# Reordering VectorE's residual add, context copy, moments and picks in an attention turn, and moving two small steps to ScalarE and GpSimd

**Trace summary.** The page is one execution under the profiler, slowest core; times in us unless marked ns, Lnnn a source line. Parts: engine busy times, 40 slices in busy tenths (PEclk is TensorE's granted clock), DMA queues, the critical chain, the costliest instruction groups (busy, mean ns, idle before and its releaser), DMA issues. The chain is left out here.

```text
span 736.7 us, 18880 instructions
## 1 busy us (share of the span) xinstructions
PE 659.9 (90%) x5169; PEld 585.2 (79%) x5169; DVE 523.1 (71%) x1829; ACT 491.2 (67%) x1702; POOL 370.4 (50%) x418
## 2 busy tenths in 40 slices
PE   3999799999998789999898989989788999999764
PEld 3986699999996478887787878777468999999743
DVE  6588566666666577787878777878768677777553
ACT  4776566666665288887877878768645666666543
POOL 4200644444442656656887877573646444444500
PEclk9999899999998999999999999999979999999968
DMA  9940344544442311111222222120334644444199
GB/s 309 312 138 1 100 144 141 151 130 129 130 125 76 96 56 37 52 44 53 75 64 72 67 66 66 37 67 8 105 91 140 185 130 123 124 126 128 58 340 345
DMA packets 60424, 85.50 MB, mean 116 GB/s; under 512 B 10032, under 2 KB 46387, under 8 KB 60340
## 3 DMA queue, kind: packets, MB, share of 16 engines
q1 hardware_dynamic: 47332, 49.73, 22.0%
q0 software_dynamic: 13008, 34.69, 15.2%
HBM read 45.77 MB, written 37.44 MB: 113 GB/s over the span
## 5 line engine op out<-in xcount | busy, mean ns | idle before, releaser
L1811 PE MATMUL CC<-w_hi,turned_parts 128*128 x568 | 174.4, 349 | 1.0 <-DVE turned_parts L1336 1.0
L725 POOL DMA_INDIRECT shared<-h_rows,tok_i x71 | 69.7, 982 | 116.8 <-DVE tok_i L1243 42.7
L1811 PEld LDWEIGHTS CC<-w_hi,turned_parts 128*128 128x128 f32 x568 | 104.7, 191 | 1.5 <-issue 1.5
L742 POOL DMA_INDIRECT y_rows<-shared,y_dest x71 | 69.9, 985 | 70.6 <-DVE y_dest L1349 57.6
L818 ACT ACTIVATE shared<-CC 128x176 f32<-128x176 f32 x142 | 45.2, 318 | 75.4 <-PE CC L1811 75.4
L1811 PE MATMUL CC<-w_lo,turned_parts 128*128 x284 | 92.7, 327 | 0.0
L934 ACT ACTIVATE pr<-SS,nmax 128x128 f32<-128x128 f32 x256 | 90.5, 402 | 0.0
L1330 DVE TENSOR_TENSOR shared<-shared,CC 128x176 f32<-128x176 f32 x142 | 47.9, 337 | 48.8 <-ACT shared L818 46.0
L758 POOL TENSOR_TENSOR pr<-pr,prec 128x1024 f32<-128x1024 f32 x31 | 58.9, 1900 | 46.8 <-DVE prec L1572 46.3
L766 POOL DMA_INDIRECT yg<-y_rows,slot_i x64 | 62.7, 979 | 34.0 <-DMA y_rows<-shared 15.5
L789 POOL DMA_INDIRECT h_regions<-h_store,dest x64 | 64.1, 1002 | 30.9 <-issue 15.7
(11 more groups left out here) (376 smaller groups left out, 2086.1 us busy)
## 6 DMA issues: line engine op xcount, KB each, us to landing
yg<-h_regions SPq DMA_DIRECT2D x71, 129.0 KB
y_rows<-shared SPq DMA_DIRECT2D x71, 128.0 KB, 1.7
w_lo<-y_rows SPq DMA_DIRECT2D x9, 512.0 KB, 8.2
x_sb<-in_x_dram SPq DMA_DIRECT2D x8, 512.0 KB, 7.9
out_dram<-x_sb SPq DMA_DIRECT2D x16, 256.0 KB, 6.0
w_hi<-y_rows SPq DMA_DIRECT2D x7, 512.0 KB, 11.6
w_lo<-in_gupT_dram SPq DMA_DIRECT2D x2, 1408.0 KB, 12.3
shared<-tile_oh SPq DMA_DIRECT2D x32, 64.0 KB
```

Source lines behind the costliest of these rows:

```text
L725: pool.indirect_dma_start(out=rows[:, s % RING, 0:D], out_offset=None, in_=h_dram[:, :], in_offset=bass.IndirectOffsetOnAxis(ap=tok_i[:, s ...
L742: pool.indirect_dma_start(out=y_dram[0:TOPK * TOKENS, :], out_offset=bass.IndirectOffsetOnAxis(ap=y_dest[:, s:s + 1], axis=0), in_=y_sb[:, ...
L1811: i = pe.matmul(CC[:, 512 * (u % 2):512 * (u % 2) + GU], rows_part[:, u % 2, c * P:(c + 1) * P], weights, start=(n == 1), stop=(n == 3 * DC))
```

**Old kernel.**

- time, median of 3 runs: 738.67 us (738.51 to 739.96)
- the profiled execution: 738.54 us
- its span: 736.7 us
- busy: TensorE (matmul): 659.9 us, 90%
- busy: VectorE: 523.1 us, 71%
- busy: ScalarE: 491.2 us, 67%
- busy: GpSimd: 370.4 us, 50%
- stretch 300 to 350 us: TensorE, VectorE, ScalarE, GpSimd busy: 47.68, 38.74, 40.15, 32.33 us of 50
- context copy on VectorE (L1563): x31, mean 279 ns
- q and k copy on VectorE (L1503): x14, mean 424 ns
- root's last step on VectorE (L1520): x33, mean 161 ns

**Task.**

```python
def _layernorm(x, axis=-1, eps=1e-05):
    m = jnp.mean(x, axis=axis, keepdims=True)
    v = jnp.var(x, axis=axis, keepdims=True)
    return (x - m) / jnp.sqrt(v + eps)

# attention, x is (2, 2048, 256), blocks of 128 tokens, 8 heads of 64
xp = jnp.pad(x, ((0, 0), (2, 0), (0, 0)))
qkv = lax.conv_general_dilated(xp, conv_w, ...) + conv_b      # 3 taps, 256 -> 3*64
q, k, v = jnp.split(qkv, 3, axis=-1)
scores = causal softmax argument of (qb @ wq + bq) and (kb @ wk + bk), per block and head
ctx = jnp.einsum('bhqs,bshk->bqhk', softmax(scores), vh)
out = (einsum('bqhk,hko->bqo', ctx, wo) + bo) @ proj_w + proj_b

# mixture: h is the normed x
logits = h @ router_w.T            # top 2 of 8 experts, weights renormalised
y_e = (silu(h @ gate_e.T) * (h @ up_e.T)) @ down_e.T

x = x + 0.5 * ffn(_layernorm(x))
x = x + attn(_layernorm(x))
x = x + 0.5 * ffn(_layernorm(x))
```

**Modification.** In an attention turn, VectorE's residual add now comes ahead of picks and places, and the context copy stands between the residual add and its moments. The copy of q and k with its bias moves from VectorE to ScalarE, behind the copy of `vo`. GpSimd's two norms compute (x - mean) * rstd instead of x * rstd + shift, so VectorE's root omits the step that makes `shift`, except in the ramp and in the turns from TILES on, where ScalarE still uses it. Two waits guard `moments` against being overwritten.

```diff
--- before.py
+++ after.py
@@ -773,14 +773,14 @@
                         pool.wait_ge(t["xT"], b - 1)
                         if i == 0:
                             pool.wait_ge(t["normed"], 4)
-                        pool.tensor_scalar(ha[:, q, :], x_tile(b), arstd[:, 0:1], shift[:, 0:1], ALU.mult, ALU.add
-                                           ).then_inc(t["normed"], 1)
+                        pool.tensor_scalar(ha[:, q, :], x_tile(b), moments[:, (u - 1) % 2, 0, 0:1], arstd[:, 0:1],
+                                           ALU.subtract, ALU.mult).then_inc(t["normed"], 1)
                     if there(i - 3) and i < TILES:
                         b, q = i - 3, (u - 3) % GROUP
                         pool.wait_ge(t["rstd"], i - FIRST_RSTD + 1)
                         after(pool, t[f"sent{q}"], 32 * (b // GROUP))
-                        pool.tensor_scalar(hr[:, q, 0:D], x_tile(b), arstd[:, 1:2], shift[:, 1:2], ALU.mult, ALU.add
-                                           ).then_inc(t["routed"], 1)
+                        pool.tensor_scalar(hr[:, q, 0:D], x_tile(b), moments[:, (u - 1) % 2, 1, 0:1], arstd[:, 1:2],
+                                           ALU.subtract, ALU.mult).then_inc(t["routed"], 1)
                     for b in SENDS.get(i, ()):
                         q = b % GROUP
                         pool.wait_ge(t["dest"], b + 1)
@@ -862,6 +862,11 @@
                 def write_mask():
                     a.activation(SS[:, :].rearrange("p (h s) -> p h s", s=P), mask_heads[:, :, :], ACT.Copy
                                  ).then_inc(t["exp"], 1)
+
+                def queries(p):
+                    a.wait_ge(t["conv"], 2 * p + 1)
+                    a.activation(qk[p % 2], B[:, 0:2 * P], ACT.Identity, bias=convb_sb[:, 0:1], scale=1.0
+                                 ).then_inc(t["qk"], 1)
 
                 def turned_pair(p):
                     a.wait_ge(t["xT"], 2 * p + 2)
@@ -880,6 +885,7 @@
                                          scale=arstd[:, q:q + 1]).then_inc(t["normed"], 1)
                         if p == 0:
                             turned_pair(0)
+                            queries(0)
 
                 def turned(i):
                     if i == 0:
@@ -907,6 +913,8 @@
                     if there(i - 1):
                         a.wait_ge(t["vo"], i)
                         a.activation(vo[:, (u - 1) % 2, :], F[:, :], ACT.Copy).then_inc(t["vo_sb"], 1)
+                    if qk_pair(i) is not None:
+                        queries(qk_pair(i))
                     if there(i - POST):
                         b = i - POST
                         a.wait_ge(t["hrT"], b + 1)
@@ -1493,20 +1501,14 @@
                     sums(2, 1, 0)
                     turned_low(-2)
                     sums(3, 1, 1)
-                    queries(0)
                     root_of(moments[:, 1, :, :], 4, 2)
                     sums(4, 1, 0)
                     evict(-1)
 
-                def queries(p):
-                    v.wait_ge(t["conv"], 2 * p + 1)
-                    v.tensor_tensor(qk[p % 2], B[:, 0:2 * P],
-                                    convb_sb[:, 0:1].to_broadcast([P, 2 * P]), ALU.add).then_inc(t["qk"], 1)
-
                 def root(i):
-                    root_of(moments[:, (i - 1) % 2, :, :], i - FIRST_RSTD + 1, 1)
-
-                def root_of(m, n, more):
+                    root_of(moments[:, (i - 1) % 2, :, :], i - FIRST_RSTD + 1, 1, i >= TILES)
+
+                def root_of(m, n, more, with_shift=True):
                     v.wait_ge(t["seed"], n)
                     st.did(v.scalar_tensor_tensor(out=at[:, :], in0=arstd[:, :], scalar=-0.5, in1=arstd[:, :],
                                                   op0=ALU.mult, op1=ALU.mult))
@@ -1514,27 +1516,37 @@
                     st.did(v.scalar_tensor_tensor(out=at[:, :], in0=m[:, :, 1], scalar=EPS, in1=at[:, :],
                                                   op0=ALU.add, op1=ALU.mult))
                     st.wait()
-                    st.did(v.scalar_tensor_tensor(out=arstd[:, :], in0=at[:, :], scalar=1.5, in1=arstd[:, :],
-                                                  op0=ALU.add, op1=ALU.mult))
+                    last = v.scalar_tensor_tensor(out=arstd[:, :], in0=at[:, :], scalar=1.5, in1=arstd[:, :],
+                                                  op0=ALU.add, op1=ALU.mult)
+                    if not with_shift:
+                        last.then_inc(t["rstd"], more)
+                        return
+                    st.did(last)
                     st.wait()
                     v.scalar_tensor_tensor(out=shift[:, :], in0=m[:, :, 0], scalar=-1.0, in1=arstd[:, :],
                                            op0=ALU.mult, op1=ALU.mult).then_inc(t["rstd"], more)
+
+                def context(b):
+                    v.wait_ge(t["mha"], b + 1)
+                    v.tensor_tensor(mhaT[:, :], F[:, 0:P], mha_bias[:, 0:1].to_broadcast([P, P]), ALU.add
+                                    ).then_inc(t["mhaT"], 1)
 
                 def add_context(i):
                     b, u = i - 2, i % GROUP
                     v.wait_ge(t["out"], b + 1)
                     st.did(v.tensor_tensor(x_tile(b), x_tile(b), G[:, 0:D], ALU.add))
+                    if there(i - 1):
+                        context(i - 1)
                     st.wait()
                     v.sem_inc(t["res"], 1)
                     st.did(v.bn_stats(astats[:, 1, :], x_tile(b)))
                     st.wait()
                     v.sem_inc(passed_dve, 1)
+                    after(v, t["routed"], min(i - 4, TILES - 1) + 1)
                     v.bn_aggr(moments[:, u % 2, 1, :], astats[:, 1, :]).then_inc(t["after"], 1)
 
                 def turn(i):
                     u = i % GROUP
-                    if qk_pair(i) is not None:
-                        queries(qk_pair(i))
                     if i > 0 and (there(i + COMBINE - 1) or there(i - 3)):
                         root(i)
                     if there(i):
@@ -1548,20 +1560,18 @@
                         v.tensor_tensor(vst_lo[:, :, :].rearrange("p b n -> p (b n)"), B[:, 2 * P:4 * P],
                                         vst_hi[:, :, :].rearrange("p b n -> p (b n)").bitcast(F32), ALU.subtract
                                         ).then_inc(t["qkv"], 1)
+                    if there(i - 2):
+                        add_context(i)
                     if i in PICKS and i <= TILES:
                         if PICKS[i][1] < 4:
                             compare(*PICKS[i])
                         pick(*PICKS[i])
                     if placed(i, False):
                         place(*placed(i, False))
-                    if there(i - 2):
-                        add_context(i)
                     if there(i - POST):
                         copy_logits(i - POST)
-                    if there(i - 1):
-                        v.wait_ge(t["mha"], i)
-                        v.tensor_tensor(mhaT[:, :], F[:, 0:P], mha_bias[:, 0:1].to_broadcast([P, P]), ALU.add
-                                        ).then_inc(t["mhaT"], 1)
+                    if there(i - 1) and not there(i - 2):
+                        context(i - 1)
                     if there(i + 3):
                         turned_low(i)
                     if there(i + COMBINE):
@@ -1583,6 +1593,7 @@
                         st.did(v.bn_stats(astats[:, 0, :], x_tile(b)))
                         st.wait()
                         v.sem_inc(passed_dve, 1)
+                        after(v, t["normed"], upto(i + 4))
                         v.bn_aggr(moments[:, u % 2, 0, :], astats[:, 0, :]).then_inc(t["before"], 1)
                     if i + 1 in PICKS and PICKS[i + 1][1] == 4:
                         compare(*PICKS[i + 1])
```

**Outcome.** Run time went up by 5.1%.

The changed kernel takes 776.73 us (773.21 to 777.47, 9 runs) against 738.44 us (735.91 to 740.15, 10 runs) for the kernel before: 1.0507 times as long, 95% interval 1.0486 to 1.0528. The forecast direction came true, but the time lies 11.7 us above the range (747 to 765 us), and the loss is 38.3 us where 19 to 20 were forecast.

A forecast was written before the change was run, and what follows sets the result against it. Attention turns were taken as bound by a loop through four engines, not TensorE's sum. Added waits over turns 2 to 26 gave 21 us, less 1 to 2 us for the lighter ramp and slack: 758 us, range 747 to 765.

The forecast's parts named there:

- the sum: Over turns 2 to 26: 15 x 0.7 + 5 x 1.4 + 5 x 0.7 = 21 us of added time.
- the step less on VectorE: Root's last step (0.16 us) leaves VectorE ahead of the maximum, where it waits for the projection anyway: worth almost nothing.
- the loop from the reciprocal through GpSimd, TensorE and VectorE: Attention turns, about 8.0 us each around the change, were said to be bound by this loop, not by TensorE's sum.
- The context copy: Directly behind the residual add, it waits about 0.6 us for TensorE's context; +0.7 us in a plain turn.
- Picks and places behind the add: Ranking work, formerly hidden in VectorE's wait, is exposed behind the context: about +1.4 us; turns with four-tile picks about +0.7.
- The q and k copy on ScalarE: Takes 0.42 us off VectorE ahead of the maximum, worth almost nothing; ScalarE's extra copy in odd turns should cost little.
- The strongest other side: If TensorE's order bounds the turns, its 9.7 us idle ahead of value products returns: about 730 us; faster 0.09.
- the five with picks: Turns with picks of four tiles: about +0.7 us each, since part of the wait was free.

**Why the prediction had the direction right and the size wrong.**

**The main cause of the measured loss.** Two things cost 38.3 us. The subtraction in GpSimd's two norms made each take 1.22 to 1.23 us where multiply and add took 0.55; alone in the old kernel this took it from 738.7 to 753.1 us, +14.4. The new order on VectorE, with the q and k copy on ScalarE, the guards and the old norms, took it to 763.0 us, +24.3.

**The step that failed: GpSimd's norms had no term in the sum.** The forecast named of the new norms only the step less on VectorE; that they might take longer themselves it put at nothing, without a reason. A kernel with other pairs measured multiply then subtract at 1.23 us and add then multiply at 0.57. With 2 x 0.68 us more, GpSimd's own row (multiply 1.90, two gathers, two norms, two sends, and 0.15 to 0.3 us ahead of each DMA) takes 9.4 us, longer than the 8.0 us of a plain turn before. So it bites only where GpSimd sends rows to the second layer, from turn 10 on: with the new norms alone, turns 1 to 8, without sends, took 62.5 us (62.8 before) and turns 9 to 26 took 168.5 us (157.4 before). The old trace had the warning. The forecast took every plain turn to be bound by the loop from the reciprocal through GpSimd, TensorE and VectorE, read from a turn without sends in which GpSimd idled 2.52 us. In plain turns with sends GpSimd's work was back to back already: from one turn's first gather at 388.39 to the next one's at 396.40 us, 8.01 us, it waited for no other engine. Its share of the span, 50%, hid that.

**The context copy: right mechanism, wrong size, and a dependence missed.** The forecast said that the copy would wait about 0.6 us for TensorE's context matmuls, and that this lies on the loop from the reciprocal through GpSimd, TensorE and VectorE. The wait measured is 0.61 us, but a plain turn without sends grew from 8.0 to 8.4 us, not 8.7: from residual add to reciprocal it took 3.70 us instead of 3.23, 0.47 more where 0.7 was forecast. Moved alone, with picks still ahead of the add, the copy cost 4.1 us in all. There it waited in 19 turns (11.4 us), in the changed kernel in 28 (17.1 us).

**Picks and places behind the add: right that they lose their cover, wrong about where it is paid.** The forecast had +1.4 us in turns that place ranks, as VectorE's own time. What the traces show besides is GpSimd: it needs the destinations for its sends, waits 3.64 us for them in such a turn with the new order and the old norms (in the same place of a placing turn before it idled 0.43 us), and then the two sends stand ahead of the multiply that VectorE has released, 1.36 us after the reciprocal. From 290 to 490 us its wait for destinations grew from 3.9 us to 10.2 with the add ahead of the picks, and to 11.9 with the context ahead as well. With the context copy put back, the add ahead of the picks still took 751.1 us.

**Turns 27 to 31 had no term in the sum** and took 50.4 us instead of 44.4. With the add ahead of the picks and the context put back they took 51.3. In the first of them, in that kernel, GpSimd's multiply stood behind four sends until 3.54 us after its reciprocal, TensorE idled 3.08 us, and its granted clock then was 0.50 for 8.5 us. The other four of these turns were not taken apart.

**The q and k copy on ScalarE was taken as worth nothing and gains a little.** Moved alone it took the kernel to 735.7 us, 0.4% less. VectorE is rid of 0.42 us in odd turns, which are also those of the picks of four tiles, where it has no idle time ahead of the add.

**The strongest other side.** TensorE's idle time ahead of its value products, 9.7 us, was named as what could come back. (The row names no releaser for this wait; that it was the context copy was a reading of the program.) With the copy alone moved, this wait fell to 1.1 us and the kernel took 742.9 us, 4.1 more. In the changed kernel it is gone too, and 15.5 us of waits for GpSimd's multiply stand ahead of the turning of the probabilities (1.8 before). TensorE's idle time there was not what limited the turns.

**What stays open.** The 24.3 us of the order are not the sum of fixed prices: the context copy costs 4.1 us behind the picks and 11.9 (763.0 against 751.1) with the add ahead of them. Both delay the destinations, but GpSimd's wait for these differs by only 1.7 us between the two runs, so the cause of the higher price is not shown. With the order alone, 3.8 us of the loss in the trace lie behind turn 31 and were not traced to a cause. In the changed kernel the granted clock from 325 to 475 us was 0.95, where it was 0.98 before and in each part alone; no run tells what that cost.

**Luck in the order's total.** For the order alone 19 to 20 us were forecast and 24.3 measured, but the terms did not meet. The sum gave 21 us to turns 2 to 26; the trace of the kernel with the new order and the old norms has 15.2 us more in turns 1 to 26, 5.9 in turns 27 to 31 and 3.4 outside the turns. Plain turns without sends and the first took 2.1 us more where 4.9 were forecast, the eight plain turns with sends 7.5 (5.6), the five with places 4.5 (7.0), the five with picks 1.0 (3.5).

**What to carry to other kernels.**

Price every operation that a change rewrites, even where engine, size and number of instructions stay: on GpSimd a subtraction in a `tensor_scalar` doubled it, and the same result by adding a negated scalar keeps the price. For an engine in the loop, add up its row in the stage in question (work and the gaps ahead of DMAs) rather than reading its share of the span; an engine at 50% of the span had no room in the plain turns with sends. Before moving work behind a wait, ask which engine needs that work's result next, and what stands behind it in that engine's order.

**What the runs showed of the hardware.**

- GpSimd's `tensor_scalar` over 128 x 256 float32 took 0.55 us for multiply and add, 0.57 for add and multiply, 1.22 to 1.23 for subtract and multiply, and 1.23 for multiply and subtract. The Trainium skill, Perfetto Trace Analysis, section GPSIMD Engine Instruction, advises to time GpSimd by the spacing of starts, as its spans are unreliable. Here spacing and span agree: the two norms of a turn start 1.22 us apart (392.94 and 394.16), and the first has a span of 1.24 us.
- With TensorE idle for 3.08 us ahead of it, the stretch from 491.5 to 500 us of one run had a granted clock of 0.50, the 1.2 GHz level; from 480 to 488 us it was 1.00. Eight transposes took 1.97 us in it and 1.09 in the next turn (at 503.21 us).
- The first step of VectorE's root, over 128 x 2 values with both inputs in SBUF, usually takes 0.18 us, but 1.51 in this turn of the changed kernel, where it starts under GpSimd's multiply of the probabilities; it then ends with it, at 390.47 where GpSimd ends at 390.45:

```profile
388.55 1.90 POOL L758 TENSOR_TENSOR pr<-pr,prec 128x1024 f32<-128x1024 f32 x1
...
388.96 1.51 DVE L1513 SCALAR_TENSOR_TENSOR at<-arstd 128x2 f32<-128x2 f32 x1 [0.60 <-ACT arstd L912]
```

The Trainium skill, SBUF — State Buffer, section Who interferes with whom, says that a VectorE instruction with two inputs in SBUF contends with a GpSimd instruction that reads SBUF; this row agrees. What it cost the kernel was not tried. In this turn the maximum that follows was done at 392.00, before the projection that VectorE waited for next.
